# Four graph layers on eight cores: new order and loads of layer 0's front end, attention scores summed from z, and identity matmuls in the first waits

## The chip, the cores and the metric

One Trainium2 chip (trn2), all eight of its cores, one launch. Each core gets 16 of the 128 graphs; nothing is exchanged between cores. The metric is the device time in microseconds of the slowest core.

## The reference

128 graphs of 64 nodes with 512 features in f32. Four layers follow each other, each as `x = layernorm(x + layer(x))`. H is the pattern of nonzero entries of the adjacency.

```python
# layer 0: hypergraph convolution twice
w  = adj.reshape(N, -1)[:, :C]                    # first row of each graph's adj
Dn = 1 / einsum('nce,ne->nc', H, w)               # 0 where the sum is not positive
Be = 1 / H.sum(axis=1)
conv(x, W, b) = Dn * (H @ (Be * (H.T @ (x @ W.T)))) + b
h = relu(conv(x, W1, b1)); h = layer_norm(h, gamma, beta)      # 1024 wide
x = layernorm(x + conv(h, W2, b2) + x)
# layer 1: graph attention
y = x @ w; s = y @ a
A = tanh((s_i + s_j) / 8) * 8; A = where(A >= 0, A, 0.1 * A)
A = exp(A) * adj; A = A / A.sum(-1) * adj.sum(-1)
x = layernorm(x + A @ x @ w)
# layer 2: three graph convolutions (adj @ (x @ W) + b), relu after the first two
# layer 3: attention with 8 heads, adj and exp(-adj) added to the softmax, then W_out and b_out
```

## The kernel before

A core's 1024 nodes are eight tiles of 128 rows (two graphs each), in two groups of four; tile t uses slot c = t % 4 of every buffer, and of PSUM the banks psA[c] and psB[c]. Matrices with weights keep f32 accuracy by splitting: ScalarE casts an operand to fp32r ("hi", 512 or 1024 columns), VectorE or GpSimd forms the difference ("rest", "lo"), and `project` (defined in the TensorE block) sums hi x hi, hi x lo and lo x hi: three matmuls of 512 columns for each 128 rows of a weight. Mixing with a graph's matrix is `mix`: four f32 matmuls of 128 columns, each of them two records in the trace.

The order of the work is one list, SCHEDULE, of steps "name.tile". Each engine walks this list and does its part of each step; between engines there are only semaphores. So a step that waits on one engine holds all that stands after it in the list on that engine.

The steps of layer 0, and what they use: `h.g` (VectorE, hyperedges, L664-677) turns the loaded columns of group g into H and H/Be; `S.g` (TensorE L936, copies on ScalarE L535) multiplies these to the matrix SB of each pair of graphs; `hd.g` (VectorE, degrees_of_nodes, L679-700) makes row sums, DEG and Dn from loaded adjacency rows and a broadcast of each graph's first row. `w.i` splits piece i of the weights: 0 to 3 are W1, 4 to 7 W2 (scaled by gamma), 8 and 9 layer 1's w, 10 to 17 layer 2's weights and W_out, 18 to 25 those of q, k and v. Rests 8 to 21 are GpSimd's (L453), the others VectorE's (L620, L631). `tx.t` mixes X with SB, `txe.t` splits the result, `y1.t` projects it with W1 (24 matmuls), `relu.t` scales by Dn and adds b1 on VectorE (L740, L742) and applies relu on ScalarE, `st1.t` is the statistics and the subtraction of the mean, `rs1.t` the power -0.5 on GpSimd (L421, L423), `gs.t` scales SB by it, `t2.t` mixes (two `mix`), `t2e.t` splits, `y2.t` projects with W2 (24 matmuls), `xb.t` (GpSimd, L465) and `u.t` prepare the residual, `z1.t` adds all to z and takes its statistics, `rs2.t` is its power on GpSimd, `x1.t` its norm. `bv` and `wa` are one-time vectors: beta W2 (VectorE, then a matmul with ones that broadcasts it, L925) and w a, put on all partitions as wa_all. Layer 1: behind the norm, `x1.t` multiplies by wa_all and sums to the score s (L776); `sb.t` puts s on a row (TensorE L970), `f.t` makes the attention matrix F, `t3.t`, `t3e.t`, `y3.t`, `z2.t`, `x2.t` use it. `m0, g0, m1, g1, m2, g2` are the mixes and projections of layer 2, `xp, v, qk, s, sm, ta, av, wo` those of layer 3.

Loads: SyncE's queue brings columns of group 0, x of tile 0, the four pieces of W1 with x of tiles 1 to 3 between, gamma and beta. Then it waits for group 0's degrees and for S.0 (h_ok, S_ps) and brings group 1's columns and rows, b1 and b2 broadcast to all partitions (768 KB), W2, the vector a broadcast (256 KB), the block-diagonal adjacency AT, the masks (mrow is broadcast), and after the rests of W1 the weights of layer 1. ScalarE's queue brings group 0's rows (128 KB) and twice 64 KB of broadcast first rows. The biases of layer 2 are loaded (L319) after the last split of step w.25 and after t3.7.

The first steps of TensorE are S.0, tx.0, tx.1, S.1, y1.0, tx.2, wc.0, y1.1, y1.2, bv.4, tx.3, wa.0, t2.0, y1.3, t2.1, y2.0. relu.0 waits for b1, xb.0 for b2.

## Time and profile before

| | us |
|---|---|
| median of 3 runs (lowest, highest) | 387.76 (386.54, 389.89) |
| the profiled execution | 388.3 |
| its span, slowest core | 386.2 |
| spans of the other cores | 379.7 to 383.2 |
| mean granted TensorE clock of the slowest core | 0.993 |

The profile is one execution. Its time is the device time of the whole run and stands 2.1 us above the span, which counts from the first to the last instruction of the slowest core. All rows are of that core.

### The profile page before, as it was taken

The numbers are of one execution on the slowest core, as the hardware profiler recorded it, in microseconds if no ns is written. First come the engines' busy times: TensorE is split into PE (matmuls) and PEld (weight loads), VectorE is DVE, ScalarE is ACT, GpSimd is POOL, SyncE is SP. The second block draws the span as 40 slices with busy tenths as digits, with TensorE's granted clock in tenths as the row PEclk, the third lists the DMA queues.
The fourth block names the chain that finished last, engine by engine and source line by source line (L and its number), as shares of the span: only waits on it lengthen the run. The fifth ranks groups of instructions, "written<-read, shape, count | busy, mean of one in ns | idle before, by whom it ended". The sixth has DMA issues, their size and how long they took to land.

```text
span 386.2 us, 5780 instructions; the slowest of 8 cores (379.7 to 386.2 us)
## 1 busy us (share of the span) xinstructions
PE 354.6 (92%) x2175; PEld 306.5 (79%) x2175; DVE 253.4 (66%) x471; ACT 136.7 (35%) x334; POOL 95.5 (25%) x128
## 2 busy tenths in 40 slices
PE   1378999999999999899699999999999999999993
PEld 0366788888888888688588897987888889889882
DVE  2638999978778666888453946265754557343874
ACT  1422382321332514553330415544222241372620
POOL 1007017403234625694000190000100105100101
PEclk9999999999999999999899999999999999999998
DMA  7889640140100113242820100000100001000002
GB/s 120 276 141 236 222 144 22 50 169 1 56 28 29 36 73 137 109 163 88 105 83 0 42 0 3 0 2 0 56 2 0 0 5 64 2 2 2 2 27 81
DMA packets 13675, 24.89 MB, mean 64 GB/s; under 512 B 2368, under 2 KB 3536, under 8 KB 13648
## 3 DMA queue, kind: packets, MB, share of 16 engines
q1 hardware_dynamic: 13056, 24.00, 22.0%
q10 hardware_dynamic: 592, 0.52, 0.6%
q8 instruction: 17, 0.28, 0.3%
q14 instruction: 10, 0.08, 0.1%
HBM read 20.33 MB, written 4.19 MB: 63 GB/s over the span
## 4 chain that ended last, share of the span: by engine, by line
PE 81%; DVE 6%; DMA 6%; issue 2%; ACT 2%; POOL 1%; SPq 1%; ACTq 0%; POOLq 0%; DVEq 0%
PE ps L901 17%; PE ps L905 17%; PE ps L902 17%; PE ps L895 12%; PE ps L1023 4%; PE ps L1022 4%; PE ps L1021 4%; DMA vectors<-in_L_b 3%; DMA adjacent<-in_adj 3%; PE ps L1045 2%; PE ps L1031 2%; DVE vectors L652 1%; PE ps L1039 1%; POOL W1l L453 1%; PE ps L1001 1%
## 5 line engine op out<-in xcount | busy, mean ns | idle before, releaser
L421 POOL TENSOR_SCALAR sm<-sm 128x1 f32<-128x1 f32 x40 | 14.1, 353 | 231.4 <-DVE sm L706 195.7
L620 DVE TENSOR_TENSOR Tl<-ps,Th 128x512 fp32r<-128x512 f32 x72 | 48.3, 684 | 24.4 <-ACT Th L586 6.5
L901 PE MATMUL ps<-W1h,Th 128*128 128x512 f32 x96 | 39.4, 410 | 1.4 <-ACT Th L539 1.4
L901 PE MATMUL ps<-W2h,Th 128*128 128x512 f32 x96 | 38.3, 399 | 0.0
L902 PE MATMUL ps<-W1l,Th 128*128 128x512 f32 x96 | 38.2, 398 | 0.0
L902 PE MATMUL ps<-W2l,Th 128*128 128x512 f32 x96 | 37.5, 391 | 0.0
L568 ACT ACTIVATE R<-R 128x512 f32<-128x512 f32 x16 | 10.0, 631 | 48.4 <-DVE R L811 48.4
L423 POOL TENSOR_TENSOR sm<-sm,mhalf 128x1 f32<-128x1 f32 x40 | 25.7, 641 | 3.3
L905 PE MATMUL ps<-W1h,Tl 128*128 128x512 f32 x96 | 26.0, 392 | 0.4 <-DVE Tl L620 0.4
L709 DVE TENSOR_SCALAR R<-R,sm 128x512 f32<-128x512 f32 x24 | 17.2, 715 | 12.0 <-POOL sm L423 11.8
L905 PE MATMUL ps<-W2h,Tl 128*128 128x512 f32 x96 | 24.4, 389 | 0.0
L811 DVE TENSOR_TENSOR R<-ps,E 128x512 f32<-128x512 f32 x16 | 10.7, 685 | 20.3 <-PE ps L905 15.2
L603 ACT ACTIVATE E<-E,sm 128x64 f32<-128x64 f32 x64 | 21.3, 336 | 6.2 <-DVE sm L848 6.2
L901 PEld LDWEIGHTS ps<-W1h,Th 128*128 128x128 f32 x96 | 18.6, 193 | 5.8 <-ACT Th L539 1.8
L905 PEld LDWEIGHTS ps<-W1h,Tl 128*128 128x128 f32 x96 | 17.9, 188 | 5.0 <-DVE Tl L620 1.3
L902 PEld LDWEIGHTS ps<-W1l,Th 128*128 128x128 f32 x96 | 18.6, 194 | 3.6
L905 PEld LDWEIGHTS ps<-W2h,Tl 128*128 128x128 f32 x96 | 18.0, 188 | 3.8
L901 PEld LDWEIGHTS ps<-W2h,Th 128*128 128x128 f32 x96 | 18.0, 188 | 3.6
L902 PEld LDWEIGHTS ps<-W2l,Th 128*128 128x128 f32 x96 | 18.1, 188 | 3.4
L864 DVE TENSOR_TENSOR AA<-ps,adjacent 64x512 f32<-64x512 f32 x16 | 11.0, 687 | 14.8 <-PE ps L1039 14.7
L895 PE MATMUL ps<-AT,R 128*128 128x128 f32 x128 | 17.6, 293 | 3.2 <-ACT R L568 3.2
L895 PEld LDWEIGHTS ps<-AT,R 128*128 128x128 f32 x128 | 17.2, 209 | 4.1 <-issue 3.6
(199 smaller groups left out, 899.9 us busy)
## 6 DMA issues: line engine op xcount, KB each, us to landing
X<-in_x SPq DMA_DIRECT2D x8, 256.0 KB, 6.8
E<-in_L_W1T SPq DMA_DIRECT2D x4, 512.0 KB, 10.9
E<-in_L_W SPq DMA_DIRECT2D x4, 512.0 KB, 8.0
x<-R SPq DMA_DIRECT2D x8, 256.0 KB, 2.1
X<-x SPq DMA_DIRECT2D x8, 256.0 KB, 3.6
out<-E SPq DMA_DIRECT2D x8, 256.0 KB, 2.0
E<-in_L_Wqkv SPq DMA_DIRECT2D x2, 768.0 KB, 6.5
AA<-in_L_W2T SPq DMA_DIRECT2D x2, 512.0 KB, 12.4
```

What stands on the lines that cost most here:

```text
L421: pool.tensor_scalar(col(c, VE), col(c, MV + 1), eps, None, ALU.add).then_inc(ve, 1)
L423: return pool.tensor_tensor(col(c, RS), col(c, VE), mhalf[:, :], ALU.pow)
L603: last = act.activation(EH(c)[:, h, :], EH(c)[:, h, :], ACT.Exp, bias=col(c, NB + h), scale=SCALE, accum_out=col(c, SUM + h))
L620: return dve.tensor_tensor(lo, full, hi.bitcast(F32), ALU.subtract)
L709: return dve.tensor_scalar(dst, src, col(c, MV), col(c, RS), ALU.subtract, ALU.mult)
L895: mm = pe.matmul(dst[:, j * P:(j + 1) * P], rows[:, j * P:(j + 1) * P], M, start=True, stop=True)
L901: pe.matmul(dst, hi[k], W[0][k], start=k == 0, stop=False)
L902: pe.matmul(dst, hi[k], W[1][k], start=False, stop=False)
L905: mm = pe.matmul(dst, lo[k], W[0][k], start=False, stop=k == len(hi) - 1)
L1021: pe.matmul(dst, Wh_k, hi[:, k, :], start=k == 0, stop=False)
L1022: pe.matmul(dst, Wh_k, lo[:, k, :], start=False, stop=False)
L1023: mm = pe.matmul(dst, Wl_k, hi[:, k, :], start=False, stop=k == KD - 1)
```

## The change

SCHEDULE is a new list. TensorE's first steps are now wm.0, wm.1, S.0, wm.2, wm.3, tx.0, br.0, br.1, wm.4, br.2, wc.0, y1.0, tx.1, wm.5, br.3, tx.2, y1.1, S.1, y1.2, t2.0, tx.3, t2.1, y1.3, bv.4, y2.0, wa.0, y2.1, t2.2, sb.0, y2.2, t2.3, t3.0. VectorE's are h.0, w.0, w.1, hd.0, txe.0, h.1, w.2, w.3, w.4, relu.0, st1.0, txe.1, w.5, bv.0, w.6, txe.2, w.7, relu.1, bv.1, st1.1, hd.1, bv.2, ra.0, txe.3, bv.3. ScalarE's are w.0, w.1, S.0, txe.0, br.0, br.1, w.2, br.2, w.3, wc.0, w.4, relu.0, txe.1, w.5, br.3, w.6, txe.2. GpSimd's are xb.0, xb.1, rs1.0, rs1.1, rs1.2, w.8, rs2.0, xb.2, rs1.3, xb.3, rs2.1, w.9, and later w.10, w.11, w.12, w.13, rs2.4, rs1.7, rs2.5, rs2.6, w.14, rs2.7, w.15. The order of the transition to layer 2 is t3.7, m0.0, m0.1, y3.7, m0.2, m0.3, g0.0 to g0.3, m1.0 on TensorE; before it was t3.7, m0.0, m0.1, y3.6, y3.7, m0.2, m0.3 and so on.

In the front end the degrees no longer come from loaded rows: H/Be gets two columns more for each graph (its first row's weights and ones), so that S.g's product has Dn's sums and DEG beside SB, and hd.g copies them from PSUM. b1, b2 and a are loaded as single rows and put on all partitions by matmuls with ones (br). The pieces of W1 are cut by rows of 128 instead of by halves of the columns, and y1.0 uses them one by one. The sums of adjacency rows for layer 1 are one reduction (ra.0) of one load. The score is rs x (sum of z a - mean x sum of a). Each wm step is three matmuls of the identity into a bank that is not in use.

```diff
+WARM = 3
-    HT, An, WB, HB = (adjacent[:, k, :, :] for k in range(4))
+    HT = [adjacent[:, g, :, :] for g in range(GROUPS)]
+    An = F[:, :, :].rearrange("p c (g j) -> p (c g) j", g=2)
...
-    for half in range(2):
-        cols = slice(half * D, (half + 1) * D)
-        for k in (slice(0, 2), slice(2, 4)):
-            pieces.append((by_rows("L0_W1T")[:, k, cols], E4[:, k, cols], W1h[:, k, cols], W1l[:, k, cols], None))
+    for k in range(KD):
+        pieces.append((by_rows("L0_W1T")[:, k, :], E4[:, k, :], W1h[:, k, :], W1l[:, k, :], None))
...
         load_columns(sp, 0)
         load_x(0)
-        for i in range(W1_PIECES):
+        for i in range(2, W1_PIECES):
             load_weights(sp, i)
-            if i:
-                load_x(i)
...
-        sp.wait_ge(h_ok, 1)
-        sp.wait_ge(S_ps, 1)
+        load_x(1)
         load_columns(sp, 1)
-        load_adjacency(sp, 1)
-        for dst, name in ((b1_all, "L0_b1"), (b2_all, "L0_b2")):
-            sp.dma_start(dst, ap[name].partition_broadcast(P)).then_inc(b12_in, 16)
-        for i in range(W1_PIECES, W2_PIECES):
+        load_x(2)
+        for i in range(W1_PIECES, W1_PIECES + 2):
             load_weights(sp, i)
-        sp.dma_start(wa_all[:, :], ap["L1_a"].partition_broadcast(P)).then_inc(a_in, 16)
-        sp.wait_ge(AT_zero, 1)
+        load_x(3)
+        for i in range(W1_PIECES + 2, W2_PIECES):
+            load_weights(sp, i)
+        wait_rests(sp, W1_PIECES)
+        for i in range(W2_PIECES, FIRST + 2):
+            load_weights(sp, i)
+        sp.dma_start(An[:, :, :], ap["adj"][:, :, :]).then_inc(adj_in, 16)
...
             if step == "rs2":
                 rstd(c, n, mv2, EPS / 4).then_inc(rs2, 1)
+                pool.wait_ge(p_ok, 2 * n)
+                pool.wait_ge(rs2, n)
+                pool.tensor_tensor(col(c, S), col(c, QZ), col(c, RS), ALU.mult).then_inc(s_ok, 1)
...
-        load_adjacency(act, 0)
+        for i in range(2):
+            load_weights(act, i)
+        for row, name, n in ((b1_all, "L0_b1", DH), (b2_all, "L0_b2", D), (wa_all, "L1_a", D)):
+            act.dma_start(row[0:1, 0:n], ap[name].rearrange("(o n) -> o n", o=1)).then_inc(rows_in, 16)
+        act.dma_start(vec_rows[0:KH, :], ap["L0_gamma"].rearrange("(k p) -> k p", p=P)).then_inc(vec_in, 16)
+        act.dma_start(vec_rows[KH:2 * KH, :], ap["L0_beta"].rearrange("(k p) -> k p", p=P)).then_inc(vec_in, 16)
...
-            alone(adj_in[g], 16 * ADJ_LOADS)
-            dve.reduce_sum(RSA[:, tiles], An[:, :, :], AX.X).then_inc(degrees, 1)
...
+            dve.wait_ge(S_sb, g + 1)
+            for h, half in enumerate(halfs):
+                last = dve.tensor_copy(WD[half, tiles, :], by_graph(ps[S_HOME[g]], h)[half, :, C:HX])
+            last.then_inc(degrees, 1)
...
             if step == "x1":
                 dve.wait_ge(rs2, n)
+                dve.wait_ge(p_ok, 2 * n)
                 norm(R[:, c, D:DH], R[:, c, 0:D], c).then_inc(x1_ok, 1)
-                dve.wait_ge(x1_ok, n)
+            if step == "p":
...
+                dve.wait_ge(z1, n)
+                dve.tensor_tensor_reduce(R[:, c, D:DH], R[:, c, 0:D], wa_all[:, :], 1.0, 0.0, ALU.mult, ALU.add, col(c, PZ)).then_inc(p_ok, 1)
+                dve.wait_ge(p_ok, 2 * n - 1)
+                dve.wait_ge(mv2, n)
...
+                dve.scalar_tensor_tensor(col(c, QZ), col(c, MV), WA_NEG, col(c, PZ), ALU.mult, ALU.add).then_inc(p_ok, 1)
...
+            if step == "wm":
+                for k in range(WARM):
+                    pe.matmul(psA[2][:, 0:P], ident[:, :], ident[:, :], start=True, stop=True)
...
+            if step == "br":
+                pe.wait_ge(rows_in, 3 * 16)
+                row = (b1_all[0:1, 0:D], b1_all[0:1, D:DH], b2_all[0:1, :], wa_all[0:1, :])[t]
+                pe.matmul(BR_HOME[t], ones[0:1, 0:1].to_broadcast([1, P]), row, start=True, stop=True).then_inc(rows_ps, 1)
...
             if step == "tx":
                 alone(S_sb, 2 if c == S_HOME[1] else g + 1)
+                if t == 0 or t == S_HOME[1]:
+                    pe.wait_ge(degrees, 6 + t // S_HOME[1] * DEGREE_STEPS)
...
+                if t == 0:
+                    pe.wait_ge(t1_sb, 1)
+                    both = ((psB[0], slice(0, D)), (psA[0], slice(D, DH)))
+                    for k in range(KD):
+                        pe.wait_ge(split_hi, k + 1)
+                        for dst, cols in both:
+                            pe.matmul(dst, chunks(Th, 0)[k], W1h[:, k, cols], start=k == 0, stop=False)
+                            pe.matmul(dst, chunks(Tl, 0)[k], W1h[:, k, cols], start=False, stop=False)
+                        wait_rests(pe, k + 1)
+                        for dst, cols in both:
+                            last = pe.matmul(dst, chunks(Th, 0)[k], W1l[:, k, cols], start=False, stop=k == KD - 1)
...
```

## Rows read from the trace of the kernel before

**Rows 1.** The page: busy time of each engine, and the chain that ended last.
```profile
PE 354.6 (92%) x2175; PEld 306.5 (79%) x2175; DVE 253.4 (66%) x471; ACT 136.7 (35%) x334; POOL 95.5 (25%) x128
...
PE 81%; DVE 6%; DMA 6%; issue 2%; ACT 2%; POOL 1%; SPq 1%; ACTq 0%; POOLq 0%; DVEq 0%
```

**Rows 2.** Busy us by stretch: stretch, length, engines (instructions), granted clock, DMA share, GB/s.
```profile
0.00:22.57 22.57, 5.91 (x48) 5.41 (x48) 10.49 (x25) 5.57 (x7) 1.69 (x10) 1.00 0.79 188
...
29.40:46.30 16.90, 14.88 (x69) 11.31 (x68) 15.82 (x26) 4.07 (x8) 7.11 (x6) 1.00 0.88 251
46.30:140.00 93.70, 93.70 (x509) 80.88 (x510) 78.32 (x152) 34.06 (x64) 33.34 (x41) 1.00 0.18 63
...
180.00:200.00 20.00, 16.81 (x83) 14.19 (x82) 10.06 (x16) 5.02 (x9) 0.00 (x0) 0.91 0.58 105
...
380.20:386.20 6.00, 0.03 (x1) 0.00 (x0) 2.55 (x5) 0.00 (x0) 0.98 (x3) 0.82 0.23 87
```

**Rows 3.** The chain in order of time, 0 to 56 us: start, us, what.
```profile
1.73 10.31 DMA adjacent<-in_adj
...
18.24 11.12 DMA vectors<-in_L_b
```

**Rows 4.** Timeline, TensorE: start us, us, instructions merged.
```profile
13.36 3.75 PE L895 MATMUL ps<-QK,X 128*128 128x128 f32 x16 [6.75 <-issue]
21.53 1.12 PE L936 MATMUL ps<-adjacent 64*64 64x64 f32 x16 [4.41 <-DVE adjacent L677]
22.57 0.79 PE L901 MATMUL ps<-W1h,Th 128*128 128x512 f32 x1
...
25.93 1.07 PE L905 MATMUL ps<-W1h,Tl 128*128 128x512 f32 x4
26.84 0.39 PE L901 MATMUL ps<-W1h,Th 128*128 128x512 f32 x1
...
29.56 1.05 PE L895 MATMUL ps<-QK,X 128*128 128x128 f32 x8
...
44.20 1.02 PE L925 MATMUL ps<-vectors,ones 128*128 128x512 f32 x2
...
55.77 0.48 PE L901 MATMUL ps<-W2h,Th 128*128 128x512 f32 x1
```

**Rows 5.** Busy time by stretch, for the DMA rate (last column, GB/s).
```profile
4.00:10.00 6.00, 1.12 (x16) 0.96 (x16) 1.04 (x4) 0.00 (x0) 0.00 (x0) 1.00 0.76 110
10.00:16.00 6.00, 2.64 (x12) 2.67 (x13) 3.13 (x11) 3.28 (x6) 0.00 (x0) 1.00 0.94 321
18.00:28.00 10.00, 6.47 (x34) 5.34 (x35) 4.88 (x9) 2.26 (x4) 0.00 (x0) 1.00 0.84 119
28.00:32.00 4.00, 4.00 (x23) 3.36 (x22) 2.51 (x4) 1.33 (x3) 2.40 (x2) 1.00 1.04 397
```

**Rows 6.** Timeline: the first cast of a piece of W1, and a rest.
```profile
11.57 1.04 ACT L501 CAST W1h<-E 128x1024 fp32r<-128x1024 f32 x1 [7.93 <-DMA E<-in_L_W1T]
...
18.29 1.22 DVE L620 TENSOR_TENSOR W1l<-E,W1h 128x1024 fp32r<-128x1024 f32 x1
```

**Rows 7.** VectorE: timeline of single operations, and line 776 (ns, min/median/max).
```profile
32.68 1.55 DVE L758 TENSOR_SCALAR R<-R,sm 128x1024 f32<-128x1024 f32 x1
...
46.16 0.69 DVE L752 BATCH_NORM_STATS2 sm<-R 128x6 f32<-128x512 f32 x1
...
47.86 0.75 DVE L758 TENSOR_SCALAR R<-R,sm 128x1024 f32<-128x1024 f32 x1
...
L776 DVE CUSTOM_DVE_ANT_0 R<-R,wa_all x8: 691/692/694, 68.0 to 157.0; 128x512 f32<-128x512 f32 x8
```

**Rows 8.** GpSimd: the page's group of line 423, and timeline at 149 us.
```profile
L423 POOL TENSOR_TENSOR sm<-sm,mhalf 128x1 f32<-128x1 f32 x40 | 25.7, 641 | 3.3
...
149.45 4.76 POOL L453 TENSOR_TENSOR W1l<-E,W1l 128x1024 fp32r<-128x1024 f32 x2 [7.46 <-ACT W1l L501]
```

**Rows 9.** Timeline, TensorE, at the start of layer 2's second mix.
```profile
188.90 4.54 PE L895 MATMUL ps<-AT,R 128*128 128x128 f32 x24 [3.19 <-ACT R L568]
```

160 lines of the change are left out of this document (88 added, 72 removed).

## Prediction

> **What bounds the kernel now.** I read the page first. TensorE is busy for 92% of the span and the chain that ended last is 81% TensorE [rows 1]. An average hides stages, so the second view is the busy time by stretch [rows 2]. It shows that the share is not even. From 46.3 to 140 us TensorE has no idle time at all (93.70 of 93.70). Before 22.57 us it is busy for 5.91 us only. From 180 to 200 us it misses 3.2 us, and after 380.2 us there is a tail of 6 us in which only the last layer norm and its store run. The third view is the chain of waits in order of time [rows 3]: its longest pieces are two DMAs of the first 30 us, one of adjacency rows (10.31 us) and one of a bias (11.12 us). So a change pays in two ways: by bringing work into the first 46 us sooner, or by taking idle time out of the transition at 180 us. Everything else is covered by TensorE.
>
> What the first 46.3 us lose. TensorE is idle for 22.57 - 5.91 = 16.7 us before layer 0's first projection, y1.0, and for 2.0 us between 29.4 and 46.3 [rows 2]. Besides, it runs slowly there. In tx.0 and tx.1 16 records take 3.75 us, but tx.2 later takes 0.9 us for 8 [rows 4]: 1.95 us lost on the pair. The first 8 matmuls of y1.0, of 512 columns, take from 22.57 to 25.93 us, 0.42 each; the next 4 take 0.91, or 0.23 each [rows 4]. The granted clock column says 1.00 from the start [rows 2], but a factor of two in spacing is the step between 1.2 and 2.4 GHz, so I go by the spacing. y1.0's first half lasted from 22.57 to 26.84 (4.27 us where 12 x 0.227 = 2.72 would do): 1.55 us lost. S.0 and S.1, 1.12 us each for 16 records [rows 4], lose some 0.55 each. The front's loss is 16.7 + 2.0 + 1.95 + 1.55 + 1.1 = 23.3 us.
>
> **The change part by part.** Notation: "W1[k]" is the k-th of four pieces.
>
> *Loads.* The old front casts its first piece of W1 at 11.57 us, after a wait of 7.93 us for it [rows 6]. In the windows of the DMA engines, 4 to 10 us moved 110 GB/s and 18 to 28 us 119 GB/s, but 10 to 16 us moved 321 and 28 to 32 us 397 [rows 5]. The two slow stretches are those in which a partition broadcast (adjacency rows; b1 and b2) is in flight. The change removes these broadcasts: 2 x 64 KB per group, 512 KB for b1, 256 KB each for b2 and a. In their place come three rows of 2 to 4 KB. I take 330 GB/s from 4 us on, after 0.54 MB by then. W1[1] is on ScalarE's queue as second; ahead of it in order of issue lie columns, x of tile 0 and W1[0], 1.44 MB with itself: 4 + 0.90/0.33 = 6.7 us. If both queues share evenly, 2.1 MB go first: 8.7 us. I take 7.7. If the broadcasts are not what slows the early loads, 0.54 + 0.66 MB have come by 10 us and the rest at 321 GB/s: 12.8 us, the upper end.
>
> The Trainium skill (DMA: Bandwidth & Descriptors, Issuing engines are not separate DMA queues) says that transfers started by several engines run on the same 16 DMA engines and interleave, so that a second issuer saves issue time alone. That speaks against a gain from moving two pieces to ScalarE's queue. By it W1[1] would be at 8.7 us and the total 381.0 instead of 380.0. No row of before can separate the two, as its second queue carried only the adjacency loads.
>
> *ScalarE* issues 7 DMAs (some 3.3 us) and loads its table after them, until 5.4 us instead of 3.6; that is hidden by the wait for W1[0] (some 5.2 us). Then a cast of a piece is 1.05 us and its rest on VectorE 1.22 us [rows 6]: w.0 and w.1 are cast at 8.75 us, the copies of S.0 (0.74 us) end at 9.5, the rest of w.1 ends on VectorE at 10.0, and two small copies of the degrees at 10.3. tx.0 starts at 10.4 us, against 13.36 before.
>
> *TensorE, in its new order.* Six identity matmuls before S.0 lie in a wait. S.0 ends at 6.9 us (its operand is ready at 5.8, as hyperedges has two small operations more). wm.2 and wm.3 follow. An identity matmul costs what one of tx does, 3.75/8 = 0.47 us at the low level and 0.225 at the high one, so these six last until 9.7 us at the low one and hold TensorE busy up to 0.7 us before tx.0. I take the higher clock for what follows: tx.0 0.9 us, to 11.3. A row broadcast (br) is a 512-column f32 matmul; the nearest row is the one of ones times v_all, which took 0.85 us for its two records [rows 4] (at the low level 1.7; as one pass it would be 0.23, which bounds it from below). br.0, br.1, wm.4 (0.68), br.2: 11.3 + 0.85 x 3 + 0.68 = 14.5. wc waits for ScalarE's copies of br.0 and br.1, done by 13.6. y1.0 starts at 14.8 us.
> Its six matmuls per piece take 1.36 us. Piece 2 is cast after these copies (14.65) with its rest at 16.1, piece 3 after that of br.2, cast at 16.3, its rest at 17.55: both ahead of their turn (17.5 and 18.9). y1.0 ends at 20.3 us, against 29.56 before [rows 4].
>
> *From y1.0 to y2.0.* TensorE then runs tx.1, wm.5, br.3, tx.2 (0.9 + 0.68 + 0.85 + 0.9): 23.6. Its wait for txe.1 ends at 22.7. y1.1 takes 5.45: 29.1; S.1 29.6; y1.2 35.1; t2.0 1.8: 36.9. VectorE in the same time: st1 2.4 us (from 46.16 to 47.86 + 0.75), and for the others the time of an operation of 512 columns, 0.69 at most and 0.65 to 0.7 from start to start [rows 7]: two for the halves of relu, two for a W2 piece, two for a pair of bv, one for the rest of a tile. From relu.0 at 20.1 it reaches st1.1's end at 37.1 and gives tx.3 its degrees at 37.5: a stall of 0.65 us, the only one of this stretch. tx.3, t2.1, y1.3, bv.4: 38.4, 40.2, 45.7, 46.5. y2.0 starts at 46.5 us, and wa.0 (0.5 us) is still to do. Before, y2.0 started at 55.77 [rows 4] with wa.0 done. The front gives 55.77 - 46.5 - 0.5 = 8.8 us. VectorE was the busiest follower there, 15.82 of 16.90 us [rows 2]; it is now ahead by 9 us plus some 2 us of degree reductions that go, so it does not become the bound.
>
> *Scores from z.* Before, the score of a tile waited for rs2, then the norm (0.55) and the product with a (0.69 and 0.08 for reading the sum [rows 7]). Now the product runs on z beside rs2, and behind rs2 stands one [128,1] multiplication on GpSimd, at 0.35 us or, like the power of a half, 0.64 [rows 8]. VectorE's total rises by little; the chain is 0.7 to 1.0 us shorter. It only pays where TensorE waited for it, and between 46.3 and 140 us it never did. The new order also separates t2.2 and t2.3: y2.2 has no mix ahead of it to cover the evacuation of t2.2. I charge 0.8 us. Later, w.10 to w.13 stand in a row on GpSimd (2.4 us each [rows 8]) ahead of rs2.4 and rs1.7; counted from the end of y1.7, gs.7 is ready at 15.9 us and t2.7 is due at 20: covered. w.14 ahead of rs2.7 may hold sb.7 by 1.1 us, which is about what 140 to 160 us lost before (1.3). I take these as even.
>
> *Transition and end.* m1.0 waited until 188.9 us [rows 9] for a relu whose bias was loaded only once the last split of the query and key weights was done. That chain begins at the end of y3.7 and has the same steps after it, as has TensorE. It stays at 3.2 us. The tail is untouched.
>
> **Sum.** 8.8 - 0.8 = 8.0 us. The profiled execution took 388.3 us for a span of 386.2; 388.3 - 8.0 = 380.3, and as the median of the runs is 387.8, 0.5 us below that execution, it is 379.8. I say 380.0.
>
> **Rivals.**
> *The clock falls back (382.3).* If 0.7 us of idle ahead of tx.0, or the idle time before S.0, is enough to leave TensorE at the low level, tx.0, br.0 and br.1 pay for it until 4.4 us of unbroken work are done, as between 21.5 and 25.9 us [rows 4]: 2.3 us. For it: tx.0 and tx.1 stayed low for all of 3.75 us. Against it: the identity matmuls leave hardly a gap. The Trainium skill (TensorE: Matmul & The Clock Gate, HAM oscillation) says that waits for data between bursts bring the array back to half rate, which is this rival; the trace agrees, as S.1 came low again after 4.4 us of idle.
> *The loads stay slow (385).* W1[1] at 12.8 us moves everything behind it by 5.1 us: a gain of 3. For it: W1 came last of several transfers, and all eight cores load at once. Against it: 321 to 397 GB/s wherever no broadcast was under way.
> *VectorE sets the pace (383).* Beside GpSimd some of its operations took twice their time (a subtraction of 1024 columns at 1.55 us, another of the same size at 0.75 [rows 7]). Four such in the front cost 3 us.
> *More comes back (375.5).* The shorter score chain and the new order also take the 1.3 us near 145 and the 3.2 us at 188.9: 380.0 - 4.5. For the latter nothing in the chain of the biases speaks.
> *Slower (391).* rs2 on GpSimd now ends with a wait for VectorE's two products, and all that follows in its queue waits too. If this chain, product (0.77), small operation (0.16), multiplication and two handovers (0.5), is uncovered in each of the eight tiles of layer 1, TensorE stands for 1.4 us at each sb: 8 x 1.4 = 11.2 us, more than the front gives. It decides once the next work between y2 and sb of a tile is shorter than this chain. Against it: in most tiles a whole projection of 5.45 us stands there.
>
> **How the numbers follow.** My forecast 0.55, clock 0.13, VectorE 0.06, more 0.07, slow loads 0.13, slower 0.06. The range goes from 375.5, the better case, to 386, past the slow loads; the bound of the br price (four at 0.23 instead of 0.85, of which two are on the path) moves 1.2 us and lies in it. Measurement can tell about 1%, that is 3.9 us: faster by more is all but the last two, 0.81; within 1% 0.13; slower 0.06.
>
> **What would show it.** W1's second cast at 7.7 us and tx.0 near 10.4 (loads); spacing of 0.42 or 0.23 us in the br matmuls (clock); y1.0 from 14.8 to 20.3; y2.0 at 46.5; no idle time of TensorE above 1 us between there and 140; the 3.2 us wait of m1 still there, some 8 us earlier. I am wrong if W1[1] lands after 10 us, if GpSimd is named as releaser of sb, or if the span of the middle (y2.0 to m1.0) grows by over 2 us.

## The result, and the profile after

The kernel after takes 388.8 us (median of 20 runs) beside 388.06 us for the kernel before (20 runs); the ratio is 1.0039, with a 95% interval from 1.0021 to 1.0057. So the change makes the kernel slower by 0.4%, where 380.0 us was forecast. The profiled execution took 391.1 us with a span of 389.2: it is 2.3 us above the median, so what its rows show beside those of before is more than the 0.4% of the ratio. A few executions of each kernel, in which the cores of one die ran at a lower clock, are left out of every ratio, so where a median and a ratio below differ, the ratio is the one to read.

The page of the kernel after, its line of busy time and its chain, beside [rows 1]:

```profile
PE 367.4 (94%) x2219; PEld 314.3 (81%) x2219; DVE 253.2 (65%) x479; ACT 138.5 (36%) x338; POOL 96.5 (25%) x135
...
PE 88%; DVE 4%; DMA 3%; ACT 1%; issue 1%; POOL 1%; POOLq 0%; ACTq 0%; DVEq 0%
```

TensorE is busy for 12.8 us more than before, and a larger part of the chain is its own. Its only new work that the result needs are the four row broadcasts and two more columns for each graph in S; the rest of the added time is identity matmuls and matmuls at half the clock. The busy time by stretch (stretch, length, TensorE, weight loads, VectorE, ScalarE, GpSimd, granted clock, DMA share, GB/s), cut where [rows 2] and [rows 5] were:

```profile
0.00:24.05 24.05, 16.22 (x62) 11.27 (x62) 9.40 (x25) 6.71 (x9) 1.69 (x10) 1.00 0.75 230
...
48.00:140.00 92.00, 91.43 (x499) 78.45 (x497) 72.43 (x147) 29.63 (x56) 36.44 (x42) 1.00 0.15 52
140.00:180.00 40.00, 34.62 (x190) 28.83 (x188) 33.19 (x64) 15.72 (x30) 24.80 (x29) 1.00 0.28 102
180.00:200.00 20.00, 19.34 (x93) 16.19 (x94) 12.18 (x21) 6.92 (x13) 3.32 (x4) 0.91 0.26 87
...
4.00:10.00 6.00, 1.72 (x20) 1.33 (x19) 2.79 (x8) 2.33 (x2) 0.00 (x0) 1.00 0.98 257
10.00:16.00 6.00, 4.05 (x18) 3.78 (x19) 2.21 (x8) 1.68 (x3) 0.00 (x0) 1.00 0.90 286
```

The early DMA rate did rise, from 110 to 257 GB/s between 4 and 10 us, as the partition broadcasts went. What the forecast expected of the transition is there as well, and more: 180 to 200 us miss 0.7 us instead of 3.2. New are 5.4 us of idle time between 140 and 180. And y1.0, forecast for 14.8 us, starts at 24.05. TensorE's timeline to there (start us, us, instructions merged), beside [rows 4]:

```profile
8.80 1.15 PE L971 MATMUL ps<-adjacent 64*64 64x66 f32 x16 [4.28 <-DVE adjacent L696]
9.88 2.93 PE L946 MATMUL ps<-ident 128*128 128x128 f32 x12
14.76 2.05 PE L920 MATMUL ps<-QK,X 128*128 128x128 f32 x8 [1.95 <-DVE per_node L704]
16.73 3.78 PE L964 MATMUL ps<-vectors,ones 1*128 1x512 f32 x4
20.44 1.65 PE L946 MATMUL ps<-ident 128*128 128x128 f32 x6
22.02 2.07 PE L964 MATMUL ps<-vectors,ones 1*128 1x512 f32 x2
...
24.05 0.80 PE L993 MATMUL ps<-W1h,Th 128*128 128x512 f32 x1
24.64 0.63 PE L994 MATMUL ps<-W1h,Tl 128*128 128x512 f32 x1
...
28.06 0.39 PE L994 MATMUL ps<-W1h,Tl 128*128 128x512 f32 x1
28.29 0.63 PE L997 MATMUL ps<-W1l,Th 128*128 128x512 f32 x2
...
31.51 1.05 PE L920 MATMUL ps<-QK,X 128*128 128x128 f32 x8
```

From 14.76 us on TensorE works without a gap, and yet all of it is at the lower of the two clock levels until about 28 us: tx.0 takes 1.97 us from start to start, each broadcast (two records) 1.86, and y1.0's matmuls begin 0.43 apart, where 0.23 is their spacing at 2.4 GHz and 0.43 that at 1.2. The operand form in the fourth line is the one to notice: `1*128`, a matmul that uses one row of the array. ScalarE's timeline shows why tx.0 starts late:

```profile
7.07 1.04 ACT L505 CAST W1h<-E 128x1024 fp32r<-128x1024 f32 x1 [1.58 <-DMA E<-in_L_W1T]
11.95 1.04 ACT L505 CAST W1h<-E 128x1024 fp32r<-128x1024 f32 x1 [3.83 <-DMA E<-in_L_W1T]
```

The second piece of W1 has its cast at 11.95 us (forecast 7.7; 10.5 in the mean over the cores), and S.0's copies stand behind it.

The milestones of TensorE on the slowest core of both (core 7), each read from its timeline, and the time between them:

| | before | after | longer by |
|---|---|---|---|
| start to y1.0 | 22.57 | 24.05 | 1.5 |
| y1.0 to y2.0 | 33.2 | 33.3 | 0.1 |
| y2.0 to m1.0 | 133.1 | 137.0 | 3.9 |
| m1.0 to the last matmul | 190.3 | 187.8 | -2.5 |

The 3.9 us are 1.5 us of idle time more (6.59 us of it in this stretch, 5.10 before) and 2.4 us of TensorE being busy for longer. Of these, about 0.5 us is wa.0, which now stands in this stretch, and 1.7 us is the clock: after the wait of 2.0 us for m0.3, the first projection of g0 took 4.43 us, its neighbours 2.75. Before, the same thing happened after the wait of 3.2 us, to m1.0. The two windows, first of before, then of after:

```profile
190.00:192.00 2.00, 2.00 (x11) 2.00 (x11) 0.70 (x2) 1.04 (x2) 0.00 (x0) 0.50 0.96 237
```

```profile
182.00:184.00 2.00, 2.00 (x7) 1.54 (x6) 2.00 (x4) 0.91 (x2) 0.93 (x2) 0.50 0.00 0
```

The granted clock is 0.50 in both, with TensorE busy throughout. So each of these two waits cost its own length and then 1.6 to 1.7 us of slow matmuls.

Three questions follow: why the front end gained nothing, where the new idle time comes from, and what the scores and the identity matmuls do in it.

### The profile page after: what moved, and what is told of

Its sections match the earlier page's. It is cut to its first block, busy times and chain, and to the rows that moved or that the text cites. A ratio compares the mean times of both kernels' runs of the same rounds, so it can differ in the third digit from the quotient of the medians.

```text
span 389.2 us, 5893 instructions; the slowest of 8 cores (383.4 to 389.2 us)
## 1 busy us (share of the span) xinstructions
PE 367.4 (94%) x2219; PEld 314.3 (81%) x2219; DVE 253.2 (65%) x479; ACT 138.5 (36%) x338; POOL 96.5 (25%) x135
## 4 chain that ended last, share of the span: by engine, by line
PE 88%; DVE 4%; DMA 3%; ACT 1%; issue 1%; POOL 1%; POOLq 0%; ACTq 0%; DVEq 0%
PE ps L926 18%; PE ps L927 18%; PE ps L930 18%; PE ps L920 12%; PE ps L1072 4%; PE ps L1074 4%; PE ps L1073 4%; DMA E<-in_L_W1T 3%; PE ps L1082 2%; PE ps L1096 2%; PE ps L964 2%; DVE R L723 1%; PE ps L1090 1%; PE ps L993 1%; DVE sm L815 1%
## 5 line engine op out<-in xcount | busy, mean ns | idle before, releaser
L419 POOL TENSOR_SCALAR sm<-sm 128x1 f32<-128x1 f32 x40 | 15.8, 395 | 230.3 <-DVE sm L720 188.3
L632 DVE TENSOR_TENSOR Tl<-ps,Th 128x512 fp32r<-128x512 f32 x72 | 48.1, 685 | 22.6 <-ACT Th L576 7.6
L926 PE MATMUL ps<-W1h,Th 128*128 128x512 f32 x88 | 35.8, 407 | 0.0
L927 PE MATMUL ps<-W1l,Th 128*128 128x512 f32 x88 | 34.3, 390 | 0.0
L421 POOL TENSOR_TENSOR sm<-sm,mhalf 128x1 f32<-128x1 f32 x40 | 24.8, 619 | 3.3
L930 PE MATMUL ps<-W1h,Tl 128*128 128x512 f32 x88 | 23.7, 391 | 0.0
L615 ACT ACTIVATE E<-E,sm 128x64 f32<-128x64 f32 x64 | 21.4, 338 | 6.1 <-DVE sm L873 6.1
L836 DVE TENSOR_TENSOR R<-ps,E 128x512 f32<-128x512 f32 x16 | 10.8, 689 | 17.4 <-PE ps L930 12.5
L926 PEld LDWEIGHTS ps<-W1h,Th 128*128 128x128 f32 x88 | 17.0, 193 | 3.7 <-issue 0.2
L930 PEld LDWEIGHTS ps<-W1h,Tl 128*128 128x128 f32 x88 | 16.8, 191 | 3.6
L927 PEld LDWEIGHTS ps<-W1l,Th 128*128 128x128 f32 x88 | 16.6, 188 | 3.1
L461 POOL TENSOR_TENSOR X<-X,vectors 128x512 f32<-128x512 f32 x8 | 10.3, 1289 | 32.6 <-ACT vectors L529 22.4
L576 ACT CAST Th<-ps 128x512 fp32r<-128x512 f32 x24 | 13.8, 582 | 12.4 <-PE ps L920 12.4
```

The source lines that it names most:

```text
L419: pool.tensor_scalar(col(c, VE), col(c, MV + 1), eps, None, ALU.add).then_inc(ve, 1)
L421: return pool.tensor_tensor(col(c, RS), col(c, VE), mhalf[:, :], ALU.pow)
L615: last = act.activation(EH(c)[:, h, :], EH(c)[:, h, :], ACT.Exp, bias=col(c, NB + h), scale=SCALE, accum_out=col(c, SUM + h))
L632: return dve.tensor_tensor(lo, full, hi.bitcast(F32), ALU.subtract)
L926: pe.matmul(dst, hi[k], W[0][k], start=k == 0, stop=False)
L927: pe.matmul(dst, hi[k], W[1][k], start=False, stop=False)
```

## The experiments

Each ratio is to runs of the kernel before made beside it. The names in the table are those of the kernels tried below; the others have their ratio in the text. "y1.0" is the mean over the eight cores of the time at which y1.0 starts, read from each core's timeline; its length is from its first matmul to the next step.

| | ratio to before | interval | y1.0 starts | its length | y2.0, core 7 |
|---|---|---|---|---|---|
| before | 1 | | 22.6 | 6.6 to 8.0 | 55.8 |
| after | 1.0039 | 1.0021 to 1.0057 | 22.2 | 6.9 to 8.3 | 57.3 |
| e1_no_identity | 0.9974 | 0.9954 to 0.9994 | 20.0 | 7.1 to 8.4 | 53.4 |
| f2_w1_one_queue | 1.0028 | 1.0002 to 1.0053 | 21.4 | 6.9 to 8.4 | 52.6 |
| f3_rows_dense | 0.9931 | 0.9895 to 0.9967 | 18.5 | 5.6 | 50.2 |
| f4_combined | 0.9979 | 0.9950 to 1.0008 | 14.2 | 5.6 to 6.8 | 52.4 |
| g1_rows_padded | 0.9907 | 0.9877 to 0.9936 | 18.9 | 5.6 | 48.4 |
| g2_combined_padded | 0.9918 | 0.9896 to 0.9941 | 13.8 | 5.5 to 6.1 | 51.8 |
| g3_dense_no_identity | 0.9878 | 0.9853 to 0.9903 | 18.4 | 5.6 | 49.9 |
| h1_padded_no_identity | 0.9860 | 0.9825 to 0.9894 | 18.2 | 5.6 | 48.4 |
| h2_padded_one_queue | 0.9864 | 0.9832 to 0.9895 | 18.2 | 5.6 | 48.5 |
| i2_early_y1_no_identity | 0.9967 | 0.9948 to 0.9987 | 14.2 | 7.4 to 8.4 | 53.1 |

### Without the identity matmuls

```diff
-WARM = 3
+WARM = 0
```

> The changed kernel without any identity matmul (WARM = 0). Theory A, they cost: wm.4 (1.65 us) and wm.5 (0.67 us) stand on the path and do not raise TensorE's clock, so y1.0 starts 1.6 us sooner (22.4 instead of 24.05 us), the matmuls still start 0.42 us apart until some 4 us into y1.0, and the time is about 2 us below the changed kernel's. Theory B, they hold the clock up: without them the low spacing lasts longer and the time is the same or higher.

386.89 us, ratio 0.9974: 0.65% less than after. y1.0's length did not change, so in this place the identity matmuls bought nothing and cost their own time: wm.4 took 1.58 us between the broadcasts and wm.5 0.76 us behind y1.0, together 2.3 of the 2.5 us. wm.0 to wm.3 lay in waits: ahead of S.0 and of tx.0 TensorE was still idle on all eight cores.

### The broadcasts behind y1.0

```diff
-... tx.0 br.0 br.1 wm.4 h.1 w.2 br.2 w.3 wc.0 w.4 y1.0 tx.1 relu.0 ...
+... tx.0 h.1 w.2 w.3 y1.0 br.0 br.1 br.2 wc.0 w.4 tx.1 relu.0 ...
```

> The changed kernel with br.0, br.1, br.2, wc.0 and w.4 behind y1.0 in the list and without wm.4. Theory: the three row broadcasts (1.9 us each on TensorE at the low clock) and their copies on ScalarE, which hold back the casts of W1's pieces 2 and 3, are what keeps y1.0 from starting at 18.2 us, where its operand is ready. Expected: y1.0 starts near 18.2 us and ends near 27.5 (31.5 in the changed kernel); the time falls by 2 to 4 us. Rival, W1's last pieces arrive too late in any case: y1.0 ends within 1 us of 31.5, no gain.

393.2 us, ratio 1.0118 (1.0078 to 1.0157). y1.0 started 4.6 to 9.1 us sooner on the eight cores, and all of that was lost: relu.0 stood behind w.4, whose scales wait for the broadcasts, and txe.1 behind relu.0, so on the slowest core VectorE was idle for 9.3 us in one piece, until ScalarE's cast in w.4, and TensorE waited 3.0 us for the cast of txe.1. The run mixes the place of the broadcasts with a bad order behind them and tells neither theory from the other. It shows one thing beside them: on six of the eight cores the clock was at the higher level when the one-row broadcasts began and at the lower one (granted 0.50) behind them, with no idle time between; on cores 1 and 3 it stayed up.

### The scores as before, in the new order

```diff
-                pool.tensor_tensor(col(c, S), col(c, QZ), col(c, RS), ALU.mult).then_inc(s_ok, 1)
...
+                dve.tensor_tensor_reduce(R[:, c, 0:D], R[:, c, D:DH], wa_all[:, :], 1.0, 0.0, ALU.mult, ALU.add, col(c, S)).then_inc(s_ok, 1)
```

> The changed kernel with layer 1's scores as before (norm, then product with a), in VectorE's order each x1 at the place of the p step. Theory that the new scores cost: the 1.4 us that TensorE waits for GpSimd's multiplication at 161.7 us and part of the 3.6 us behind it go, and 2 us or more come back. Rival, the loss between 140 and 180 us comes from the order of the steps and not from the scores: the 5.4 us of idle time there stay within 1 us, and the time is the same or up to 3 us longer, as the chain to each sb is longer.

394.6 us, ratio 1.0162 (1.0131 to 1.0193). The longest wait of TensorE between 55 and 200 us on core 1, the slowest (line, what it waited for, us in sum, times, longest):

```profile
PE ps L1006 <- DVE sm L787: 4.0, 2, 3.8
```

This is sb waiting for VectorE's product. In the new order the scores from z are worth 1.2%. The run moves each x1 to the place of its p step as well, so the 1.2% is for both together.

### The order of before, behind the new front end

The list of after up to xb.3, then the list of before:

```diff
-... bv.4 rs1.3 relu.2 gs.2 xb.3 y2.0 wa.0 y2.1 t2.2 u.0 st1.2 relu.3 rs2.1 z1.0 w.9 p.0 ...
+... bv.4 rs1.3 relu.2 gs.2 xb.3 wa.0 u.0 st1.2 y2.0 y2.1 t2.2 relu.3 z1.0 p.0 t2.3 st1.3 sb.0 ...
```

> The changed kernel's list up to y1.3 and behind it the order of the kernel before (each p step behind its z1). Theory that the new order of layers 0 and 1 costs: the idle time of TensorE between 140 and 180 us falls from 5.4 to near the 1.9 us of the kernel before, m1.0 starts 2 us sooner, and the time falls by up to 2 us. Rival: the idle time stays, so it is the work itself (GpSimd holding VectorE) and not the order.

391.5 us, ratio 1.0099 (1.0065 to 1.0133). From y2.0 to m1.0 it took 134.0 us on core 7, 3.0 less than after, and TensorE's idle time between 140 and 180 us was 3.1 us instead of 5.4. So the new order does lengthen the middle. But this list also puts wa.0, u.0 and st1.2 ahead of y2.0, and there the time went: from y1.0 to y2.0 took 36.4 us instead of 33.3 on core 7, and in the mean over the cores y2.0 came at 57.5 us instead of 55.4. The wait for the bias at m1.0 was back too (1.2 us).

### The scores from z alone

The kernel before, with these lines in the steps rs2, p and x1 (one p behind each z1 in the list), and nothing else:

```diff
+                pool.tensor_tensor(col(c, S), col(c, QZ), col(c, RS), ALU.mult).then_inc(s_ok, 1)
...
+                dve.tensor_tensor_reduce(R[:, c, D:DH], R[:, c, 0:D], wa_all[:, :], 1.0, 0.0, ALU.mult, ALU.add, col(c, PZ)).then_inc(p_ok, 1)
...
-                dve.tensor_tensor_reduce(R[:, c, 0:D], R[:, c, D:DH], wa_all[:, :], 1.0, 0.0, ALU.mult, ALU.add, col(c, S)).then_inc(s_ok, 1)
```

> The kernel before, with the scores of layer 1 summed from z and multiplied on GpSimd, and nothing else. In the order of after, the scores from z were worth 1.6% of the kernel (undoing them: 394.6 against 388.5 or so). Theory 1 (it is the scores themselves, whatever the order): here too the time falls, by 2 to 6 us, to 382 to 386, and TensorE's idle time in 60 to 140 us falls. Theory 2 (undoing them was dear only because the new list puts the steps sb close behind the sums, where the old chain is longer): here nothing changes, 387.2 to 388.5 (ratio 0.998 to 1.002). Rival on the slower side: GpSimd's product stands behind a rest of 2.4 us, VectorE's operations grow longer beside it: 389 to 390.

391.1 us, ratio 1.0064 (1.0030 to 1.0098), the expectation's rival on the slower side. In the order of before the new score is a loss, in the order of after a gain. The waits on core 7 from 50 to 160 us:

```profile
PE ps L916 <- DVE sm L801: 1.6, 1, 1.6
PE ps L910 <- ACT QK L552: 1.6, 1, 1.6
```

Neither is at sb: what is late are VectorE's reciprocals of a row sum and the scaled SB of a tile. VectorE does the product with a at another place of the list, and one small operation more for each tile. That these hold up what stands behind them is likely, but no run tests it.

### W1 on one queue

```diff
-        for i in range(2, W1_PIECES):
+        for i in range(W1_PIECES):
             load_weights(sp, i)
...
-        for i in range(2):
-            load_weights(act, i)
```

> The kernel after, with all four pieces of W1 on SyncE's queue, in order, and none on ScalarE's. In after the second piece was seen 10.8 us after its issue and all four within about 1.5 us of each other. Theory 1 (the two queues share the transfer engines evenly, so pieces issued on both finish together): now the pieces land one after the other, the first cast at about 7, the second at about 9 instead of 11.95, tx.0 at 12 to 13 instead of 14.8, y1.0 at 22 instead of 24.05, and the total falls by 1 to 2 us against after, to 387 or so (ratio to before 0.996 to 1.000). Theory 2 (the second piece is late because the chip moves no more bytes in that time, whatever the order): the second cast stays at 11 to 12 and the time within 0.3 us of after's (ratio 1.002 to 1.005). y1.0 needs all four pieces, so the last one's landing, about 12 us, should not move in either.

The second cast moved from 11.95 to 8.72 us on core 7 and tx.0 from 14.76 to 11.53, which fits that queues that hold transfers at the same time share the engines. Core 7 is the best case: in the mean over the cores tx.0 came 0.9 us sooner (12.4, after 13.3) and y1.0 0.8 us. The time did not move beyond its interval (1.0028, after 1.0039).

### The broadcasts over 128 rows of x

```diff
-                pe.matmul(BR_HOME[t], ones[0:1, 0:1].to_broadcast([1, P]), row, start=True, stop=True).then_inc(rows_ps, 1)
+                if t < 3:
+                    pe.matmul(BR_HOME[t], ones[:, 0:1].to_broadcast([P, P]), X[:, 0, :], start=True, stop=True).then_inc(rows_ps, 1)
+                else:
+                    pe.matmul(BR_HOME[t], ones[0:1, 0:1].to_broadcast([1, P]), row, start=True, stop=True).then_inc(rows_ps, 1)
```

> The kernel after, with the three matmuls that broadcast b1 and b2 (br.0 to br.2) taken over 128 rows of x of tile 0 instead of over one row; what they write is sums of x instead of b1 and b2, so these two vectors are left out of the result. Same number of columns, same place. Theory 1 (matmuls of one row count as little work for the chip, so the clock that tx.0 has reached on some cores falls back under them): with 128 rows the clock stays or comes up, br.1 or br.2 run at 0.9 us each instead of 1.86 on most cores, wm.4 at 0.8 instead of 1.58, y1.0 starts at 21 to 22 on the slowest core instead of 24.05 and its first matmuls at 0.22 us, and the total falls by 2 to 4 us against after (ratio to before 0.993 to 0.999). Theory 2 (the gaps between the steps decide, not the rows used): clocks and times as in after, within 0.4 us of it.

385.5 us, ratio 0.9931, 1.1% less than after; this kernel leaves b1 and b2 out of the result. TensorE's timeline on core 3, first of after, where tx.0 had reached the higher clock (8 records in 1.06 us), then of this kernel:

```profile
13.39 1.13 PE L920 MATMUL ps<-QK,X 128*128 128x128 f32 x8 [1.99 <-DVE per_node L704]
14.45 3.77 PE L964 MATMUL ps<-vectors,ones 1*128 1x512 f32 x4
18.15 1.65 PE L946 MATMUL ps<-ident 128*128 128x128 f32 x6
```

```profile
12.48 1.13 PE L920 MATMUL ps<-QK,X 128*128 128x128 f32 x8 [1.63 <-DVE per_node L704]
13.45 1.88 PE L965 MATMUL ps<-X,ones 128*128 128x512 f32 x4
15.17 0.83 PE L946 MATMUL ps<-ident 128*128 128x128 f32 x6
...
16.95 0.50 PE L996 MATMUL ps<-W1h,Th 128*128 128x512 f32 x1
17.29 0.40 PE L997 MATMUL ps<-W1h,Tl 128*128 128x512 f32 x1
```

With one row the four records took 3.70 us and everything behind them stayed slow. With 128 rows they took 1.72, and y1.0 ran 0.23 us apart from its second matmul on, on all eight cores; in before, after and e1 it began slowly on all eight.

### All of the front end's parts together

f2, and this front:

```diff
-xb.0 wm.0 h.0 wm.1 xb.1 w.0 rs1.0 w.1 hd.0 S.0 txe.0 wm.2 wm.3 tx.0 br.0 br.1 wm.4 h.1 w.2 br.2 w.3 wc.0 w.4 y1.0 tx.1 relu.0 st1.0 wm.5
-rs1.1 rs1.2 txe.1 w.5 br.3 bv.0 w.6 tx.2 y1.1
+xb.0 wm.0 h.0 wm.1 xb.1 w.0 rs1.0 S.0 wm.2 wm.3 hd.0 tx.0 txe.0 wm.4 w.1 w.2 w.3 y1.0 h.1 br.0 br.1 tx.1 txe.1 relu.0 st1.0 br.2 wc.0 w.4
+br.3 rs1.1 rs1.2 w.5 bv.0 w.6 tx.2 y1.1
```

> The kernel after with W1 on one queue, S.0's copy ahead of W1's second cast on ScalarE, the broadcasts of b1, b2 and a behind y1.0 (br.0, br.1 between y1.0 and tx.1; relu.0 ahead of w.4), and no wm.5; scores from z and identity matmuls stay. Theory 1 (the gain that was forecast was real and was lost to W1's landing, to broadcasts at the low clock ahead of y1.0 and, where these stood behind, to relu.0 behind w.4): tx.0 at 12, y1.0 at 14.5 to 16, relu.0 at 24, y2.0 at 51 to 54 instead of 57.3, total 382 to 386 (ratio to before 0.985 to 0.995). Theory 2 (whatever TensorE does earlier in the front end is given back, since VectorE's and ScalarE's chain of splits, degrees and statistics sets y2.0): y2.0 at 56 or later, total 388 to 390.

387.6 us, ratio 0.9979. y1.0 started at 12.6 to 16.5 us, and then the one-row broadcasts behind it brought the clock down again. On core 7 y1.0 ended, at the higher level, at 19.36 us; br.0 and br.1 together still took only 1.91 us, but then br.2 alone took 1.86, br.3 1.98, tx.2 1.72, and y1.1 began 0.43 apart. The granted clock there, in two windows:

```profile
20.00:21.00 1.00, 1.00 (x4) 0.26 (x2) 0.00 (x0) 0.48 (x1) 0.00 (x0) 1.00 1.11 350
...
22.00:24.00 2.00, 2.00 (x7) 1.25 (x7) 0.40 (x1) 0.59 (x1) 0.00 (x0) 0.50 0.99 336
```

TensorE was busy without a gap in both, so no idle time brought this clock down. All eight cores show the same fall before br.3 is done. The early start was spent there.

### Padded rows

b1, b2 and a are loaded into row 0 of tiles that VectorE has set to zero, and the broadcast takes all 128 rows.

```diff
+        dve.memset(vectors[:, 0:DH + D], 0.0).then_inc(rows_zero, 1)
+        dve.memset(wa_all[:, :], 0.0).then_inc(rows_zero, 1)
...
+        act.wait_ge(rows_zero, 2)
...
-                row = (b1_all[0:1, 0:D], b1_all[0:1, D:DH], b2_all[0:1, :], wa_all[0:1, :])[t]
-                pe.matmul(BR_HOME[t], ones[0:1, 0:1].to_broadcast([1, P]), row, start=True, stop=True).then_inc(rows_ps, 1)
+                row = (b1_all[:, 0:D], b1_all[:, D:DH], b2_all[:, :], wa_all[:, :])[t]
+                pe.matmul(BR_HOME[t], ones[:, 0:1].to_broadcast([P, P]), row, start=True, stop=True).then_inc(rows_ps, 1)
```

> The kernel after, with b1, b2 and a loaded into row 0 of tiles that VectorE has set to zero, and the broadcasts taken over all 128 rows (127 of them zeros): the same result as after, the same number of columns. With 128 rows of x in this place (f3_rows_dense) the clock held, y1.0 began at 0.23 us each on all cores and the kernel took 385.5 instead of 389.4. Theory 1 (what counts is how many rows of the array a matmul uses, whatever they hold): as there, y1.0 at 17 to 20 us, all cores at 0.23, total 384.5 to 386.5 (ratio to before 0.990 to 0.997). Theory 2 (zeros count as little, the values have to toggle): clocks as in after, br at 1.86 us for a pair, y1.0 at 22 to 24 at 0.43 each, total 389 to 390.

384.7 us, ratio 0.9907, 1.3% less than after. Rows of zeros do as well as rows of x: here the number of rows that a matmul uses mattered (1 or 128; nothing between was tried), not what they hold.

The same rows in the order of f4:

> f4_combined with the same padded broadcasts (over 128 rows). In f4_combined y1.0 ended at 19.4 on the slowest core's place, and then the one-row broadcasts ran at the low clock again and took tx.1, tx.2 and the first 8 matmuls of y1.1 with them; y2.0 was at 52.4 to 54.9. Theory 1: with 128 rows y1.0 starts at 12.5 to 15, br and y1.1 run at the high clock throughout, y1.1 starts at 23 to 26 instead of 28.5, y2.0 at 46 to 49, total 380 to 383.5 (ratio to before 0.980 to 0.990). Theory 2 (TensorE would only wait longer for VectorE and ScalarE): y1.1 earlier, but idle time of over 3 us ahead of y2.0, y2.0 at 51 or later, total 386 to 388. If padded zeros do not hold the clock, 387 to 388 as f4_combined.

385.2 us, ratio 0.9918, so the second theory's time. y1.0 started 5 us sooner than in g1 and y2.0 no sooner: from y1.0 to y2.0 it took 36.6 to 37.2 us on cores 0, 3 and 7 instead of 31.0. The broadcasts, formerly ahead of y1.0, are now in it, and VectorE holds TensorE for 1.6 us (txe.2) and 1.2 us (hd.1).

### Identity matmuls again, now that the rows are dense

f3, and for the second kernel g1, each with

```diff
-WARM = 3
+WARM = 0
```

> f3_rows_dense (broadcasts over 128 rows of x of tile 0, so b1 and b2 are left out of the result) without the 18 identity matmuls. Without them the kernel after was 0.65% faster, since each identity step ahead of y1.0 only took its own time. Theory 1 (the identity matmuls do raise the clock, and only the one-row matmuls behind them lost it again; with those dense the identity matmuls are worth their time): tx.0 at 1.97, br.0 and br.1 at 1.86 each, y1.0's first half at 0.43, total 1 to 3 us above f3_rows_dense (386.5 to 388.5; ratio to before 0.996 to 1.001). Theory 2 (identity matmuls are worth nothing in any place): 383.5 to 385.5, at or below f3_rows_dense.

383.3 us, ratio 0.9878: not the first theory's 386.5. This kernel too leaves b1 and b2 out. The same with the whole result:

> g1_rows_padded (the same result as after) without the 18 identity matmuls. Theory 1 (they are worth nothing in any place, since each core's y1.0 starts fast once tx.0 and the broadcasts have run dense): 383 to 384.5, at or up to 1.5 us below g1_rows_padded (ratio to before 0.987 to 0.991), y1.0 at 17 to 19.5 and at 0.23 us from its start. Theory 2 (g3 was fast for another reason, and the identity matmuls do bring the clock up for tx.0): 385.5 or more, y1.0's first matmuls at 0.43.

382.9 us, ratio 0.9860 (0.9825 to 0.9894), the best of all together with h2 to h4. Its timeline on core 7:

```profile
12.49 2.04 PE L923 MATMUL ps<-QK,X 128*128 128x128 f32 x8 [4.62 <-DVE per_node L707]
14.32 3.35 PE L967 MATMUL ps<-vectors,ones 128*128 128x512 f32 x6
...
17.77 0.50 PE L996 MATMUL ps<-W1h,Th 128*128 128x512 f32 x1
18.11 0.40 PE L997 MATMUL ps<-W1h,Tl 128*128 128x512 f32 x1
```

tx.0 starts after 4.6 us of idle time and is slow, the six broadcast records begin slowly, and in their midst the clock comes up: 3.29 us, where e1's six of one row took 5.28 and three pairs at the higher level take 2.67 (f3, core 3: 1.72 for br.0 and br.1, 0.95 for br.2). y1.0 is fast without any identity matmul.

But where y1.0 follows tx.0 with no broadcast between, they are worth their time. g2 with the same edit:

> g2_combined_padded without identity matmuls. Theory 1: y1.0 about 1.5 us sooner, at 11.5 to 13, with its first matmuls at 0.43 on the cores where tx.0 is slow; the two waits of 1.6 and 1.2 us stay or grow by what y1.0 gains; y2.0 at 48 to 50, total 382 to 384 (ratio 0.984 to 0.989), so level with h1_padded_no_identity. Rival: the identity matmuls did matter in this place, since y1.0 follows tx.0 closely: y1.0 at 0.43 for most of its length on all cores, total as g2_combined_padded, 385.

386.9 us, ratio 0.9967 (0.9948 to 0.9987), 0.5% more than g2. The rival came true. Core 3, first g2, then i2:

```profile
10.06 1.13 PE L921 MATMUL ps<-QK,X 128*128 128x128 f32 x8 [1.59 <-DVE per_node L705]
11.02 0.83 PE L947 MATMUL ps<-ident 128*128 128x128 f32 x6
12.63 0.47 PE L994 MATMUL ps<-W1h,Th 128*128 128x512 f32 x1 [0.78 <-ACT Th L550]
12.94 0.39 PE L995 MATMUL ps<-W1h,Tl 128*128 128x512 f32 x1
```

```profile
10.53 2.04 PE L921 MATMUL ps<-QK,X 128*128 128x128 f32 x8 [3.14 <-DVE per_node L705]
14.03 0.77 PE L994 MATMUL ps<-W1h,Th 128*128 128x512 f32 x1 [1.45 <-ACT Th L550]
14.59 0.63 PE L995 MATMUL ps<-W1h,Tl 128*128 128x512 f32 x1
```

Without them y1.0 took 7.4 to 8.4 us on the eight cores, with them 5.5 to 6.1. wm.4 lies in the wait for txe.0 and costs nothing there: from the end of tx.0 to y1.0 it is 1.44 us in g2 and 1.46 in i2.

### W1's landing and the new idle time, with the clock repaired

h1 with f2's edit:

> h1_padded_no_identity with the four pieces of W1 on SyncE's queue alone. Theory 1 (the even sharing of the queues delays the second cast, and with it the degrees, S.0's copy and tx.0): tx.0 at 10.5 to 12, y1.0 at 15.5 to 17.5 instead of 17 to 19.5, time 1 to 2 us less than h1 (ratio 0.983 to 0.988). Theory 2 (y1.0 and what follows it wait for the last bytes of W1 and the work of VectorE behind them, so the order of landing changes nothing): y1.0 within 0.5 us and the time within 0.5 us of h1.

Ratio 0.9864, the time of h1, and y1.0 starts at 18.2 us in both. But the run did not change what it was to test: the second cast, behind which the degrees, S.0's copy and tx.0 stand, came at 9.5 us in the mean over the cores, and at 9.4 in h1. tx.0 started 2.8 us behind it in both, at 12.3 and 12.2 us. What an earlier landing is worth is therefore not shown.

g2, with four splits moved:

```diff
-... t2.7 w.14 p.6 ... t3.5 w.15 y3.4 rs3.4 f.6 w.16 z2.4 f.7 w.17 sb.7 t3e.6 y3.5 w.18 ...
+... t2.7 p.6 ... t3.5 y3.4 rs3.4 f.6 z2.4 f.7 sb.7 w.14 t3e.6 w.15 y3.5 w.16 w.17 w.18 ...
```

> g2_combined_padded with the four splits w.14 to w.17 (whose GpSimd rests of 2.4 us stand ahead of the power and the score of tile 7, and beside VectorE's small operations of x1.7) moved behind sb.7, t3e.6 and y3.5. In after TensorE waited 1.4 us at sb.7 for GpSimd's product, 1.6 us at t3.7 and 2.0 us at m0 for VectorE, where before had 1.9 us in all of 140 to 180. Theory 1 (GpSimd's rests hold tile 7's chain, in the queue and by slowing VectorE's operations beside them): the wait at sb.7 goes, those at t3.7 and m0 fall to under 1 us each, 2 to 3 us less than g2_combined_padded (ratio to before 0.973 to 0.984). Theory 2 (the chain of tile 7 is VectorE's own and the rests only move to stand in front of rs3.5 to rs3.7): the waits stay at 4 to 5 us in sum, or come back at m0 and at the projections of q, k and v behind it; time within 1 us of g2_combined_padded or above it.

Ratio 0.9903 (0.9879 to 0.9927), level with g2. On core 3, between 140 and 185 us, the wait for GpSimd's product at sb.7 (1.3 us) is gone, that at t3.7 is 1.0 us instead of 1.6 and that at m0 0.7 instead of 2.0; a longer one, of 2.9 us at the cast of t3e.7 behind w.20, has come.

The same in h1, with w.20 moved too:

```diff
-... z2.5 w.19 w.20 z2.6 t3.6 y3.6 t3e.7 t3.7 ...
+... z2.5 w.19 z2.6 t3.6 y3.6 t3e.7 w.20 t3.7 ...
```

> h1_padded_no_identity with w.14 to w.17 behind sb.7, t3e.6 and y3.5, and w.20 behind t3e.7. Theory 1 (the order of the rests costs the new idle time): waits of TensorE in 140 to 180 us of under 3 us in sum instead of 5 to 6, no wait of 2.9 us at the projection behind t3e.7, time 1.5 to 3 us less than h1 (ratio 0.981 to 0.987). Theory 2 (another wait takes their place, for the biases or the weights of q, k and v loaded later): a wait of 2 us or more at m0.2, g0 or m1.0, time within 1 us of h1.

382.9 us, ratio 0.9857 (0.9827 to 0.9887), the time of h1. The waits from 140 to 200 us on core 7, of h1 and of h3:

```profile
PE ps L923 <- DVE R L822: 2.0, 1, 2.0
PE ps L1027 <- DVE R L726: 1.6, 1, 1.6
PE ps L1023 <- POOL sm L468: 1.3, 1, 1.3
```

```profile
PE ps L923 <- DMA X<-x: 3.5, 1, 3.5
PE ps L1027 <- DVE R L726: 1.0, 1, 1.0
```

In h3 the cast stood free, and TensorE reached m0.0 2.0 us sooner after y2.0. What it gained it then stood for at the last mix of m0, which needs the last tile of layer 1. On core 3 VectorE's sum is the releaser there, with 2.7 us. TensorE's idle time between 140 and 180 us fell only from 5.5 to 4.8 us in the mean over the cores.

> h2 and h3 together. If both parts are real, 380 to 382.5 (ratio 0.979 to 0.986); if neither, as h1.

382.7 us, ratio 0.9857 (0.9814 to 0.9900). Both parts together are worth no more than either, that is nothing.

### An order for the early y1.0

i2, with three steps moved:

```diff
-... w.5 bv.0 w.6 tx.2 y1.1 txe.2 gs.0 w.7 S.1 y1.2 t2.0 relu.1 w.8 rs2.0 xb.2 bv.1 st1.1 tx.3 hd.1 bv.2 ...
+... w.5 tx.2 txe.2 bv.0 w.6 y1.1 gs.0 w.7 S.1 y1.2 t2.0 relu.1 w.8 rs2.0 xb.2 bv.1 hd.1 st1.1 tx.3 bv.2 ...
```

> g2_combined_padded without identity matmuls, with tx.2 and txe.2 ahead of bv.0 and w.6, and hd.1 ahead of st1.1. Theory 1 (the order decides): no waits of over 0.5 us between y1.0 and y2.0, y2.0 at 45 to 47.5 on most cores instead of 48 to 50 in h1_padded_no_identity, total 379.5 to 381.5 (ratio to before 0.977 to 0.983). Theory 2 (VectorE and ScalarE as a whole are the bound of this stretch): the waits come back elsewhere, y2.0 at 48 or later, 382 to 383.5.

390.5 us, ratio 1.0065 (1.0040 to 1.0090), a miss by 10 us. VectorE's wait at txe.2 was gone, but ScalarE got to gs.0, the scaling of SB for t2.0, only behind w.6 and txe.2: TensorE waited 3.8 us for it, and y2.0 came at 55.6 to 57.9 us. In a single list for all engines, moving a step for one of them also moved it for ScalarE, and the wait with it.

## Why the prediction was wrong

The step that failed first is the clock: the prediction let TensorE run at the higher level from tx.0 on, and it ran at the lower one until well into y1.0. Two more terms were mis-sized, the landing of W1's second piece and the idle time between 140 and 180 us. All three signs of being wrong that it named came: the second cast after 10 us, GpSimd as releaser of sb, and a middle that grew by over 2 us. One by one:

*The loads: half right, and late.* That the partition broadcasts slowed the early loads holds (110 GB/s before, 257 after, between 4 and 10 us). The rate taken, 330 GB/s, was not reached (257 and 286), and both queues carried what they held side by side: the second cast came at 11.95 us on the slowest core and at 10.5 in the mean, not at 7.7. The Trainium skill (DMA: Bandwidth & Descriptors, Issuing engines are not separate DMA queues) says that transfers started by different engines interleave on the same DMA engines. The trace agrees: with the same pieces on one queue (f2) the second was cast at 8.72 us on core 7, and tx.0 came 0.9 us sooner in the mean. From the second cast to tx.0 the forecast had 2.7 us, and it took 2.8; so tx.0 was late by what the load was late. Even in the best kernel, h1, the second cast is at 9.4 us in the mean.

*The clock: the step that failed.* "I take the higher clock for what follows" was wrong for the broadcasts and y1.0. The forecast had 4.4 us from tx.0's start to y1.0; it took 9.3, and y1.0 took 7.46 instead of 5.45. The rival "the clock falls back" named the place but priced it at 2.3 us, as it took the low level to end after 4.4 us of unbroken work. After 9.3 us without a gap it had not ended: most of that work was matmuls of one row. Three runs show that. The same matmuls over 128 rows take 1.1% (f3, rows of x) and 1.3% or 5 us (g1, rows of zeros) out of the kernel, and in f4 TensorE fell from the higher level to the lower one under one-row matmuls, on all eight cores and with no idle time at all. The Trainium skill (TensorE: Matmul & The Clock Gate, What's actually happening) says that activity releases the throttle; here 9.3 us of activity did not, and the same work with 128 rows did.

The Trainium skill (TensorE: Matmul & The Clock Gate, HAM oscillation) says that waits for data between bursts of matmuls bring the array back to half rate. That holds too: in the kernel before, the matmuls ahead of the wait of 3.2 us were 0.23 us apart, and behind it the granted clock was 0.50 from 190 to 192 us. The row that the prediction gives for it, S.1 "low again" after 4.4 us of idle time, does not show it, since tx.0 and tx.1 ahead of that wait were at the low level already.

*The identity matmuls: right only elsewhere.* They brought tx.0 to the higher clock on two of eight cores in after (on none in e1), and the one-row matmuls lost it again. So their gain was nil and their cost 0.65% (e1); with padded rows they still cost some 0.5% (h1 beside g1, and g3 beside f3, intervals that overlap in each pair), since the dense broadcasts bring the clock up by themselves. In g2, where y1.0 is next, they are worth 0.5%.

*From y1.0 to y2.0: right, but for y1.0's own clock.* Forecast 31.7 us, measured 33.3; y1.0 alone is 2.0 us longer than forecast. h1, with y1.0 fast and no wm.5, took 30.6. VectorE did not become the bound in this order. It did in g2's.

*The price of a broadcast* was 0.85 us, by the row of ones times v_all. At the higher level it measured 0.86 (br.0 and br.1 of f3) and 0.95 (br.2, with another step behind it): right. In after it was 1.86. The stall of y2.2, charged at 0.8 us, measured 0.6.

*The scores: mis-sized.* Forecast at nothing. They are worth 1.2% in the new order (e3, with the place of the norm) and cost 0.6% in the old one (f1). The slower rival, GpSimd's chain uncovered at each sb, did not come: GpSimd was named at sb once, for 1.4 us at tile 7, where 1.1 had been forecast.

*140 to 180 us: missed.* Taken as even; TensorE lost 5.4 us instead of 1.9. Waits for VectorE of 1.6 us at t3.7 and 2.0 at m0.3 had not been seen, nor the 1.7 us that the lower clock cost behind the second. TensorE's lines there, and two of VectorE's ahead of the wait at t3.7:

```profile
161.74 0.32 PE L1020 MATMUL ps<-ident,sm 128*128 128x128 f32 x1 [1.37 <-POOL sm L468]
171.25 0.35 PE L1024 MATMUL ps<-ones,F 128*128 128x1 f32 x2 [1.60 <-DVE R L723]
180.54 1.13 PE L920 MATMUL ps<-AT,X 128*128 128x128 f32 x8 [1.99 <-DVE R L819]
```

```profile
167.21 2.41 DVE L815 TENSOR_TENSOR sm<-sm,per_node 128x1 f32<-128x1 f32 x1
169.54 1.56 DVE L723 TENSOR_SCALAR R<-R,sm 128x512 f32<-128x512 f32 x1
```

With the old order behind the new front (e4) the idle time there was 3.1 us, so the order accounts for 2.3 of the 3.5 us that were added. Moving GpSimd's rests away (h3) took the wait at sb.7 and shortened that at t3.7, and the one at m0.3 grew (from 2.0 to 3.5 us on core 7, to 2.7 on core 3). That fits a chain of the last tiles of layer 1 that sets the time whatever stands ahead of it, but no run tests it, and the cause of this part stays open.

*The transition: missed, for the better.* The 3.2 us wait of m1.0 was to stay. It went, and not because TensorE came late: h1 reaches m1.0 at 185.1 us, sooner than before, without that wait, and with the old order behind the new front (e4) 1.2 us of it were back. So the new order took it away. With the wait went the low clock behind it: m1.0's 24 records took 2.92 us, where [rows 9] has 4.54. That is most of the 2.5 us by which the stretch from m1.0 on is shorter.

*The sum.* Core 7 of after against the forecast: tx.0 4.4 us late (the load), 4.9 us more from tx.0 to y1.0 and 1.6 more from there to y2.0 (the clock and wm.4, for the most part), 2.6 more from y2.0 to m1.0, where the forecast had 134.4, and 2.5 less behind it. That is 11.0 us, and the profiled execution was 10.8 us above the 380.3 forecast for it.

From after to h1 are 1.8%, 6.9 us: the rows and the identity matmuls. h1 at 382.9 us is 2.9 above the forecast. Of these some 2 us are tx.0, at 12.2 us in the mean instead of 10.4, since the second cast is at 9.4 instead of 7.7. With S.0's copy ahead of w.1, tx.0 does come sooner (10.0 to 11.9 us in g2), in an order that then loses it to VectorE.

## What to carry to other kernels

Here matmuls that used one row of the array took TensorE's time and did not keep its clock up, and padding them with zero rows gave 1.3%; try that when what follows such a matmul is on the critical path. The filler matmuls were worth their place only directly ahead of dense work and inside a wait, so check each place by taking it away alone. A wait of TensorE can cost more than its length: look at the clock of the matmuls behind it as well. When work is brought forward in a front end, write down which engine has the next deadline, since the start of TensorE's first large step (13.8 us in g2, 18.2 in h1) did not decide the total.

## What the runs showed of the hardware

The rows in use, not the values in them, decided the clock: broadcasts over 128 rows, all but one of them zeros (g1), left y1.0 at 0.23 us spacing on all cores, as did 128 rows of x (f3), and broadcasts of one row left it at 0.43 (after). In f4 the granted clock fell from 1.00 to 0.50 within gapless work, under one-row matmuls with a mix among them.

The granted clock in the windows did not always show the level. Core 7 from 16 to 18 us in after and in f2, with broadcasts of 1.86 us each in both:

```profile
16.00:18.00 2.00, 2.00 (x6) 1.25 (x6) 0.54 (x1) 0.59 (x1) 0.00 (x0) 1.00 1.06 366
```

```profile
16.00:18.00 2.00, 2.00 (x8) 1.48 (x7) 0.11 (x2) 1.53 (x2) 0.00 (x0) 0.50 1.01 356
```

The spacing of equal matmuls is the safer reading. And a VectorE operation on 128x1 elements, 150 ns in the median of its eight instances, took 2.41 us once (after, core 7, at 167.2 us), while GpSimd worked on rests of 2.4 us each.
